# Set-up order, the bands' first block, and the place of the bands' side products in a two-layer block

### What is the reference?

```python
xn = _layernorm(x)
disp = heads(xn @ W_disp); val = heads(xn @ W_val)
strain = windows(disp, 64) - disp[:, :, :, None, :]
bond = gelu(strain @ W_strain + rel_emb @ W_pos) @ W_bond
damage = sigmoid(gelu(strain @ W_dmg + b_dmg) @ W_dmg_out + b_dmg_out)
weights = softmax(where(cmask, bond - 10.0 * damage, -inf))
attn = einsum('bntd,bntde->bnte', weights, windows(val, 64)) @ W_cproj
t = x * rsqrt(mean(x * x) + EPS) * scale          # on xn
route = top-4 softmax of t @ gate_w.T + gate_b
ffn = xn + sum_e route[e] * (swiglu(t @ w1[e].T + b1[e]) @ w2[e].T + b2[e])
x = x + attn + ffn                                # then layer 1 in the same way
```

### What was edited?

In the set-up, the small weights are loaded in another order and by another queue (the value and output weights move from ScalarE's queue to SyncE's). TensorE waits first for four of them only; the row, weight and gate transposes are interleaved, with weight groups 0 to 3 before the AD products and 4 to 7 behind them. VectorE's normalisations are put in another order.

In the band stage, block 0 is taken in two halves; the subtraction is issued as four instructions that write the differences in the order of the band (elements 16 bytes apart), so that the exponential reads and writes contiguously. The side products stand together ahead of turn(0) (five for g = 0, six for g = 1) and ahead of turn(1) (the other three or two), in place of the dummy matmuls (keep_busy), and alternate between two PSUM banks; VectorE, not ScalarE, empties them.

```diff
-                sp.dma_start(b2r[:], t_in["L0_ffn_mlp2_b"]).then_inc(d_mlp_w, 16)
+                sp.dma_start(wval[:], t_in["L0_attn_W_val"]).then_inc(d_pad, 16)
+                for half in range(2):
+                    sp.dma_start(wcp[64 * half:64 * half + 64, :, :],
+                                 t_in["L0_attn_W_cproj"].rearrange("(g r) n -> r g n", g=G)).then_inc(d_pad, 16)
+                sp.dma_start(b2r[:], t_in["L0_ffn_mlp2_b"]).then_inc(d_pad, 16)
...
-            for b in range(B):
-                statistics(b)
-                if b:
-                    scaled(b - 1, 0, XN, xn_ready)
-            scaled(0, 1, TF, tf_ready)
-            scaled(1, 1, TF, tf_ready)
-            scaled(B - 1, 0, XN, xn_ready)
-            scaled(2, 1, TF, tf_ready)
-            scaled(3, 1, TF, tf_ready)
+            statistics(0)
+            statistics(1)
             v.wait_ge(misc_pe, 1)
             v.memset(gwT[:, E0:], 0.0)
             v.tensor_copy(gwT[:, 0:E0], S[0][:, 0:E0])
             v.tensor_copy(relT[:], S[0][0:BD, 64:64 + WIN])
             v.tensor_copy(b1T[:], S[0][:, 128:128 + E0]).then_inc(misc_sb, 1)
-
-            v.wait_ge(d_attn_w, 16 * 12)
+            scaled(0, 0, XN, xn_ready)
+            statistics(2)
+            scaled(1, 0, XN, xn_ready)
+            statistics(3)
+            scaled(2, 0, XN, xn_ready)
+            v.wait_ge(d_attn_w, 16 * 9)
             v.wait_ge(const_ready, 2)
             for s in range(2):
                 v.tensor_tensor(wblk[:, s, :, :], wrep[:, s, :].unsqueeze(1).to_broadcast([P, HG, BD]),
-                                mask8[:].unsqueeze(2).to_broadcast([P, HG, BD]), ALU.mult)
+                                mask8[:].unsqueeze(2).to_broadcast([P, HG, BD]), ALU.mult).then_inc(blk_ready, 1)
+            scaled(0, 1, TF, tf_ready)
+            scaled(1, 1, TF, tf_ready)
+            scaled(3, 0, XN, xn_ready)
+            scaled(2, 1, TF, tf_ready)
+            scaled(3, 1, TF, tf_ready)
+            v.wait_ge(misc_pe, 2)
+            v.tensor_copy(PT[:], S[0][:, 256:256 + WIN]).then_inc(misc_sb, 1)
             link(v.memset(lred[:], 0.0))
...
+                act.dma_start(gw[:], t_in["L0_ffn_gate_w"]).then_inc(d_gate_w, 16)
+                act.dma_start(rel[:], t_in["L0_attn_rel_pos_emb"]).then_inc(d_gate_w, 16)
+                act.dma_start(b1r[:], t_in["L0_ffn_mlp1_b"]).then_inc(d_gate_w, 16)
+                act.dma_start(wdisp[:], wd.rearrange("k (g n) -> k g n", g=G)).then_inc(d_gate_w, 16)
...
+            turned_rows(0)
+            turned_weights(0)
+            turned_rows(1)
+            turned_weights(1)
+            turned_rows(2)
+            turned_weights(2)
+            act.wait_ge(wad_pe, 1)
+            act.copy(wad[:], S[1][:]).then_inc(wad_sb, 1)
+            act.wait_ge(d_attn_w, 16 * 9)
+            turned_gates(0)
+            turned_weights(3)
+            turned_gates(1)
+            turned_rows(3)
+            turned_gates(2)
+            turned_gates(3)
...
+            turned_weights(4)
+            turned_weights(5)
...
+            pe.wait_ge(const_ready, 1)
+            pe.wait_ge(d_gate_w, 64)
+            pe.transpose(S[0][:, 0:E0], gw[:], ident[0:E0, 0:E0])
+            pe.transpose(S[0][0:BD, 64:64 + WIN], rel[:], ident[0:WIN, 0:WIN])
+            pe.transpose(S[0][:, 128:128 + E0], b1r[:, 0:2 * I0:2], ident[0:E0, 0:E0]).then_inc(misc_pe, 1)
+            for g in range(G):
+                last = pe.transpose(S[6][:, P * g:P * g + P], wdisp[:, g, :], ident[:])
+            last.then_inc(wt_pe, 1)
+            rows(0)
+            pe.wait_ge(wt_sb, 1)
+            pe.wait_ge(d_mlp_w, 32)
+            weights(0)
+            rows(1)
+            weights(1)
+            rows(2)
+            weights(2)
             pe.wait_ge(misc_sb, 1)
+            pe.wait_ge(d_attn_w, 16 * 9)
             pe.matmul(S[0][:, 256:256 + WIN], wpos[:].rearrange("k h c -> k (h c)"), relT[:], start=True, stop=True).then_inc(misc_pe, 1)
+            pe.wait_ge(blk_ready, 2)
             for g in range(G):
                 for s in range(2):
                     at = P * (2 * g + s)
+                    last = pe.matmul(S[1][:, at:at + P], wdispT[:, g, :], wblk[:, s, :, :].rearrange("p h c -> p (h c)"),
                                      start=True, stop=True)
             last.then_inc(wad_pe, 1)
+            gate_rows(0)
+            weights(3)
+            gate_rows(1)
+            rows(3)
+            gate_rows(2)
+            gate_rows(3)
...
-            pe.wait_ge(d_mlp_w, 48)
-            for i in range(8):
-                if i >= 2:
-                    pe.wait_ge(mlp_sb, i - 1)
-                src, e = (w1r, 4 * i) if i < 4 else (w2r, 4 * i - 16)
-                for n in range(4):
-                    last = pe.transpose(S[6 + i % 2][:, P * n:P * n + P], src[:, e + n, :], ident[:])
-                last.then_inc(mlp_pe, 1)
+            for i in range(4, 8):
+                weights(i)
...
-            rtT = w1T[0:E0, 0:NT, :]
+            SIDES = ([0, 1, 2, 3, 4], [5, 6, 7]) if g < G - 1 else ([0, 1, 2, 3, 4, 5], [6, 7])
-            diffs = [wtT[:, 16 * n:16 * n + 16, :].rearrange("p a t -> p (a t)").rearrange("p (n q j) -> p n q j", n=32, j=4) for n in range(2)]
+            diffs = [wtT[:, 16 * n:16 * n + 16, :].rearrange("p a t -> p (a t)").rearrange("p (g s n) -> p g s n", g=NG, n=4) for n in range(2)]
...
+            def parts_of(k):
+                return ((0, HALF), (HALF, NG)) if k == 0 else ((0, NG),)
...
+            def side_bank(i):
+                return ZT[:, 8:12, :] if i % 2 else WB[:, 2]
+
+            def pair_of(i):
+                return 2 * (i // 4) + i % 2, i % 4 >= 2
...
-                    v.tensor_reduce(mx[:, par], zt, AX.XY, ALU.max).then_inc(mx_ready, 1)
-                    v.wait_ge(mx_ready, m + 1)
                     if k >= 2:
-                        v.wait_ge(ex_ready, m - 1)
-                    v.tensor_tensor(diffs[par], zt, mx[:, par].unsqueeze(2).unsqueeze(3).to_broadcast([P, 32, JQ, 4]),
-                                    ALU.subtract).then_inc(zs_ready, 1)
+                        v.wait_ge(ex_ready, 5 * g + k)
+                    for f, l in parts_of(k):
+                        v.tensor_reduce(mx[:, par, 4 * f:4 * l], zt[:, 4 * f:4 * l], AX.XY, ALU.max).then_inc(mx_ready, 1)
+                        v.wait_ge(mx_ready, 5 * g + (k + 1 if k else f // HALF) + 1)
+                        for i in range(4):
+                            last = v.tensor_tensor(diffs[par][:, f:l, :, i].rearrange("p g (q j) -> p g q j", j=4),
+                                                   zt[:, 4 * f + i:4 * l:4],
+                                                   mx[:, par, 4 * f + i:4 * l:4].unsqueeze(2).unsqueeze(3).to_broadcast([P, l - f, JQ, 4]),
+                                                   ALU.subtract)
+                        last.then_inc(zs_ready, 1)
...
+                def side(i):
+                    bank = side_bank(i)
+                    if g < G - 1:
+                        v.wait_ge(ad_pe, 8 + i + 1)
+                        v.tensor_copy(AD[:, i // 4, i % 4, PAD:PAD + T], bank.rearrange("p n t -> p (n t)")).then_inc(ad_sb, 1)
+                        return
+                    p, product = pair_of(i)
+                    v.wait_ge(side_pe, i + 1)
+                    if product:
+                        a = ACC[:, NT * p:NT * p + NT, :]
+                        v.tensor_tensor(a, a, bank, ALU.add).then_inc(side_sb, 1)
+                    else:
+                        v.tensor_copy(w1T[0:E0, NT * p:NT * p + NT, :], bank[0:E0]).then_inc(side_sb, 1)

                 for k in range(NT):
                     weigh(k)
+                for i in SIDES[0]:
+                    side(i)
                 for k in range(NT):
+                    if k == 1:
+                        for i in SIDES[1]:
+                            side(i)
                     turn(k)
                     divide(k)
...
-                    if g == G - 1:
-                        bias(k)
...
-                    act.activation(zs[:, k % 2].rearrange("p g s n -> p g n s"), diffs[k % 2].rearrange("p (g n) q j -> p g n (q j)", n=4), ACT.Exp
-                                   ).then_inc(ex_ready, 1)
-
-                def side(i):
-                    if g < G - 1:
-                        act.wait_ge(ad_pe, 8 + i + 1)
-                        act.copy(AD[:, i // 4, i % 4, PAD:PAD + T], WB[:, 2].rearrange("p n t -> p (n t)")).then_inc(ad_sb, 1)
-                    elif i % 2 == 0:
-                        act.wait_ge(side_pe, i + 1)
-                        act.copy(rtT, WB[0:E0, 2]).then_inc(side_sb, 1)
+                    for f, l in parts_of(k):
+                        act.wait_ge(zs_ready, 5 * g + (k + 1 if k else f // HALF) + 1)
+                        act.activation(zs[:, k % 2, f:l], diffs[k % 2][:, f:l], ACT.Exp).then_inc(ex_ready, 1)
...
                 def side(i):
```

(108 more changed lines are left out.)

6 lines of the change are left out of this document (removed).

### What does the profiler show before the change?

How to read it: one execution, slowest core, us unless ns; L and a number is a source line. 1 busy time by engine, 2 the same in 40 slices (tenths; PEclk the granted TensorE clock), 3 DMA queues, 4 the chain that set the end, 5 groups by cost and what they waited for, 6 DMA issues and landing times. The chain is left out here.

```text
span 1263.2 us, 23844 instructions
## 1 busy us (share of the span) xinstructions
PE 1078.8 (85%) x10043; PEld 582.2 (46%) x10043; DVE 962.4 (76%) x1189; ACT 823.7 (65%) x886; POOL 168.4 (13%) x265
## 2 busy tenths in 40 slices
PE   4499888889798599998988689987799999998578
PEld 3233333333487233333333688435445566465234
DVE  6899999999734999999997635584485776667146
ACT  2699999999643799999998622430366655554244
POOL 4100000000410000000000502237500000000710
PEclk9699999999789799999999799997599999899679
DMA  9200000000191200000000570001314435231100
GB/s 325 54 2 1 2 1 2 2 1 1 36 274 26 50 2 1 2 1 2 1 1 2 155 178 22 1 1 36 98 35 125 120 115 146 80 86 50 50 23 26
DMA packets 71754, 67.45 MB, mean 53 GB/s; under 512 B 6148, under 2 KB 63200, under 8 KB 71648
## 3 DMA queue, kind: packets, MB, share of 16 engines
q1 hardware_dynamic: 65832, 55.11, 15.5%
q0 software_dynamic: 3840, 10.43, 3.1%
q10 hardware_dynamic: 1976, 0.39, 0.2%
HBM read 41.80 MB, written 20.97 MB: 50 GB/s over the span
## 5 line engine op out<-in xcount | busy, mean ns | idle before, releaser
L550 DVE SCALAR_TENSOR_TENSOR ring<-AD,PT 128x1808 f32<-128x1808 f32 (+15 forms) x128 | 284.2, 2220 | 3.8 <-POOLq L532 3.2
L695 PE MATMUL LG<-ring,lred 128*32 128x456 f32 (+15 forms) x2048 | 232.4, 573 | 1.3 <-ACT ring L647 1.3
L1820 ACT ACTIVATE EX<-SS 128x1024 f32<-128x1024 f32 x128 | 131.4, 1030 | 130.3 <-PE SS L1608 55.6
L1890 DVE TENSOR_REDUCE MX<-SS 128x2 f32<-128x1024 f32 x119 | 144.5, 1218 | 70.5 <-PE SS L1608 51.0
L637 ACT ACTIVATE ring<-ring 128x3616 f32<-128x3616 f32 (+15 forms) x50 | 169.9, 3399 | 3.7 <-DVE ring L550 3.7
L717 PE MATMUL SD<-DS,eyes 96*32 96x456 bf16 (+15 forms) x2496 | 157.6, 372 | 9.2 <-ACT ring L642 7.3
L645 ACT ACTIVATE ring<-ring 128x1824 f32<-128x1824 f32 (+15 forms) x78 | 141.0, 1808 | 0.0
L717 PEld LDWEIGHTS SD<-DS,eyes 96*32 96x32 bf16 x2496 | 57.9, 96 | 153.0 <-ACT ring L642 57.8
L550 DVE SCALAR_TENSOR_TENSOR ring<-AD,bdmg 128x1808 f32<-128x1808 f32 (+15 forms) x50 | 110.7, 2214 | 0.0
L695 PEld LDWEIGHTS LG<-ring,lred 128*32 128x32 f32 x2048 | 59.4, 110 | 100.2 <-issue 77.9
L730 PE MATMUL PY<-w2T,xg 128*128 128x128 f32 x512 | 74.1, 288 | 35.3 <-DVE xg L575 35.3
(11 more groups left out here) (346 smaller groups left out, 1586.9 us busy)
## 6 DMA issues: line engine op xcount, KB each, us to landing
w1s<-in_L_ffn_W SPq DMA_DIRECT2D x39, 256.0 KB
w2s<-in_L_ffn_W SPq DMA_DIRECT2D x39, 256.0 KB
band<-zs SPq DMA_DIRECT2D x8, 1024.0 KB, 9.4
wide<-band POOLq DMA_DIRECT2D x16, 380.0 KB, 9.3
wide<-band SPq DMA_DIRECT2D x16, 380.0 KB, 11.3
band<-Z SPq DMA_DIRECT2D x4, 1024.0 KB, 8.7
xs<-Z SPq DMA_DIRECT2D x4, 640.0 KB, 8.7
xl<-xs SPq DMA_DIRECT2D x10, 256.0 KB, 2.9
```

The source lines that it names most:

```text
L550: return v.scalar_tensor_tensor(out=ring[:, slot, s, :, t0:T], in0=AD[:, s, :, j + t0:j + T], scalar=extra, in1=AD[:, s, :, PAD + t0:PAD + T],
L695: mm = pe.matmul(LG[32 * b:32 * b + 32, par, s, t0:T], lred[:, s, n % 4, :], ring[:, slot, s, b, t0:T], start=(n % 4 == 0), stop=(n % 4 == 3))
L1820: act.activation(EX[:, Q % 2, hh:hh + 2, t, :], SS[:, slot, :, :], ACT.Exp, scale=SCALE1).then_inc(freed[slot], 1)
L1890: v.tensor_reduce(MX[:, t, p // 2, hh:hh + 2], pairs_of(b, name), AX.X, ALU.max).then_inc(freed[slot], 1)
```

### How long did it take before?

| what | value |
|---|---|
| time, median of 3 (lowest to highest) | 1266.8 us (1260.66 to 1272.43) |
| the profiled execution, its own time | 1264.94 us |
| its span in the trace | 1263.2 us |
| mean granted TensorE clock | 0.926 of full speed |
| TensorE matmul busy | 1078.8 us (85%) |
| VectorE busy | 962.4 us (76%) |
| ScalarE busy | 823.7 us (65%) |
| set-up | 0 to 43.6 us |
| band stage g = 0 | 330.8 to 409.4 us |
| band stage g = 1 | 696.3 to 779.6 us |

### What did the forecast say?

It took set-up to be bound by TensorE's late start and transpose tail, band stages by the way to turned rows and PE-bound tiles; -5, -10 (second stage), -6 (first) sum to -21, discounted to -19: 1248 us, range 1236 to 1267.

### What happened to the run time?

New time over old: 1.0045, so close to no change.

The changed kernel takes 1270.12 us (median of 42 runs, 1264.98 to 1280.06), beside 1264.66 us for the kernel before in 42 runs of the same session: ratio 1.0045, 95% interval 1.0033 to 1.0057. It is slower by 0.45%, some 6 us, and lies above the predicted range (1236 to 1267 us). The profiled execution took 1271.05 us.

What follows compares the result with a forecast made beforehand.

Steps and rivals of the forecast that it cites:

- The way to the first turned rows: Band stage, subtract, exponential, write, read: earlier first write mostly eaten by side products now standing before these rows, 0 to -1 us.
- the way to the other side: Band stages: VectorE's subtract pays factor two (2.29 to 4.6 us), last block 8 to 9 us later, about 1268 us; slower: 0.07.
- The first write: Band stage: halving the first block and moving the spread store to VectorE brings it some 3 us forward.
- Side products leaving the later blocks: Second band stage, last three tiles: PE-bound tiles lose products (1.15 us each) and transposes (0.6 each), about -5 us.
- The dummies ahead of the second block and the gap among them: Second band stage: dummy matmuls of 4.14 us with their gap go for two side products, -4 to -6 us.
- Set-up: Before the first layer's loop: TensorE starts earlier, two 1.09 us pairs leave the tail, chain starts 2 to 3 us sooner; -5 us.

### Why was the prediction wrong?

The prediction was 1248 us, faster by 1.5%; the kernel took 1270.1 us, slower by 0.45%. **The main cause: the store with a 16-byte step was moved from ScalarE's exponential to VectorE's subtract, and VectorE sets when the last block's differences are ready.** VectorE took the four blocks without a pause before the change, too, 4.5 us each, with ScalarE's exponentials just inside. Now four subtracts of a block take 3.74 us where one took 2.29, so the last differences come 26.1 instead of 20.2 us after a band stage's start. The 7 us of side products, which TensorE starts only behind them, follow, and the first turned rows come at 33.3 instead of 27.8 us, in both stages. With that store alone put back on ScalarE the kernel took 1263.4 us, ratio 0.9945 instead of 1.0045, and the first rows came at 27.8 and 27.7 us.

That is a gain of 0.55%, some 7 us, where 19 were predicted: other steps failed as well.

- *The way to the first turned rows was to change by 0 to -1 us. This is the step that failed most*, by 5.5 and 5.6 us. It credited the move with the shorter exponential (4.09 to 1.91 us, right) and left the subtract at its old price. That price was named in the prediction's sentence on the way to the other side (factor two, 8 to 9 us, 1268 us): the factor was 1.6 and the delay 5.9 us. It should have been the likeliest case: ScalarE, with the same store, already showed 4.09 us where a contiguous pass took 1.90, and nothing in the trace said that VectorE was exempt. That it is the step, not the split into four, was shown by a kernel that kept the split and stored contiguously: 2.48 us a block, and 1263.5 us. The Trainium skill, "SBUF — State Buffer", under "Door 1: The DMA port swizzle", says that accesses within one 16-byte line run at full bandwidth and that an access that moves to a new line pays; its rule would put the price on whichever engine takes a step of 16 bytes. The traces agree: ScalarE 1.91 to 3.96 us, VectorE 2.48 to 3.74. What no run shows is the same store with the side products ahead of the last differences: the last exponential (28.1 us after the start) and the read of the first band (27.3 and 28.1 us) were done 5 us before the first turned rows.
- *The first write was to come some 3 us forward*: it came 1.3 us forward (9.40 instead of 10.7 us after the start, in both stages). It bought nothing: the read of the first band landed 27.8 and 27.7 us after the start before, 27.3 and 28.1 us after the change. With the halved first block kept and the store and the side products put back the first rows came at 27.8 us, as before.
- *Side products leaving the later blocks: right in kind.* Predicted about -5 us for blocks 1 to 3 of the second stage, measured -3.4 (37.5 to 34.1); in the first -3.8. The product and the transposes seem to have covered VectorE's division: without them the turned rows of blocks 2 and 3 wait 0.3 us for VectorE. No run tests this by itself.
- *The dummies ahead of the second block and the gap among them were to go for two side products, -4 to -6 us: failed.* Block 0 of the second stage took 18.06 and then 18.41 us. The gap, 2.8 us in which TensorE stands in the middle of its work, did not belong to the dummies. It came back as 3.73 us within block 0's sums, in the first stage too (3.69 us), where there had been none in block 0, and after it the granted clock was 0.55 on average for 7 us. With the reads of the later bands cut to an eighth both gaps vanished and block 0 fell to 13.3 and 12.8 us. So 5.6 us a stage, more than the side products' whole gain, went to the gap and the clock. The Trainium skill, "Runtime: NRT & Kernel Launch", "Instruction fetch mechanics", says that each engine streams its instructions in blocks by a DMA queue of its own, mostly hidden. The trace agrees with the blocks, but here they were not hidden: the instruction queue's packet of 16 KB landed within the gap in both stages, at 372.4 and 745.4 us, and TensorE went on 1.65 and 1.5 us later; with the reads cut it had landed, at 368.4 and 737.0 us, before TensorE came to that place.
- *Set-up, -5 us: right in sign, mis-sized*, 1.8 us (43.63 to 41.81). The tail lost two weight pairs, 2.2 us, as reckoned; the AD products did not start 2 to 3 us sooner but 0.6 us later (28.53 for 27.95), since TensorE stood 6.8 us for the large weights, which landed at 17.2 us. The same set-up ended between 40.3 and 43.5 us in six profiled executions, so even these 1.8 us are no firm figure.

The sum by stages: set-up -1.8, first loop -0.6, first band stage +6.4, second loop 0.0, second band stage +2.6, second layer -0.5: +6.1, and the spans differ by 6.0. Within the two band stages the ways to the first turned rows add 11.1 us and block 0 adds 5.1, while blocks 1 to 3 give back 7.2. What remains open is what the store costs with the side products and the dummies back in their old places: the time rose by 7.6 us when it alone was moved to VectorE there, but the two intervals allow 3 to 12 us, and so it is not shown that this is less than the 11 us lost at the first rows.

### What carries over to other kernels?

A store or load with a step cost the engine that made it, ScalarE and VectorE alike; before moving it, find which engine works without a pause up to the next wait, and put the step on the other one. Price the moved access on its new engine by the worst contiguous-to-spread ratio that the trace shows on any engine. A gap with no named cause need not belong to the instructions that it happens to split: here, taking those out moved it. Look for a packet of the instruction queue that lands within it, and for the transfers in flight.

### What did the runs show of the hardware that was not expected?

- A step on reading costs ScalarE about as much as one on storing: 3.80 us (2 KB step, 2048 elements) and 3.96 us (16-byte step in the store, mean of eight in the kernel before) against 1.91 us contiguous on both sides.
- A 16-byte step in the store costs VectorE as well: four subtracts of a block out of PSUM took 3.74 us with it and 2.48 us without.
- TensorE stood 2.8 to 3.7 us within one row of matmuls, with no cause named in its own row, during block 0 of the band stages of five kernels. Each time it went on 1.3 to 1.7 us after a 16 KB packet of the instruction queue had landed. In the changed kernel the transfers ran at 270 GB/s there, and with the later reads cut (138 GB/s over the same stretch) it did not stand; but at 267 GB/s it did not stand either where the packet had come sooner.
- The untouched second layer took 483 to 494 us in seven profiled executions, and the same set-up 40.3 to 43.5 us in six: single spans cannot rank these kernels.
